# Five woven blocks, halved first groups, high parts multiplied first and warm-up matmuls in a graph layer on one core

### Which function is being tuned?

```python
agg = relu((adj @ x) @ W_agg)
s = sigmoid(w)[:, None]
y = x + s * agg + (1 - s) * x
out = (y - mean(y)) / sqrt(var(y) + 1e-5)     # over the 128 features of each row
```

### What was edited?

Five blocks are woven instead of three, so each load of x serves five groups; y has six banks, and the four result tiles of the second product move into two banks (those of the last block into four different ones). Ends come 11 groups apart where they were 12. The first 40 groups are still loaded whole, and split by ScalarE and VectorE in two halves each, where only the first group was. A group's products are no longer taken chunk by chunk: all products with the high part come first and wait for the high part alone, then those with the low part. Twelve matmuls on a tile of ones run before the first group. ScalarE does a small Copy at the start; the loads of the gate and of W_agg, and the Sigmoid, come later.

```diff
--- before.py
+++ after.py
@@ -34,12 +34,12 @@
 
 
 
-WOVEN = 3
+WOVEN = 5
 WOVEN_GROUPS = WOVEN * GROUPS
 ORDER = [(n % WOVEN, n // WOVEN) for n in range(WOVEN_GROUPS)] + \
         [(b, g) for b in range(WOVEN, BLOCKS) for g in range(GROUPS)]
 
-BANKS = 4
+BANKS = 6
 
 
 
@@ -48,13 +48,18 @@
 HALF_TILES = TILES // 2
 
 
+HALVED = 40
+
+WARM_UPS = 12
+
+
 X_SLOTS = 4
 
 
 Steps = namedtuple("Steps", "copy product gate mix stats root invert normalize store")
 AT = Steps(copy=0, product=0, gate=4, mix=5, stats=6, root=8, invert=9, normalize=10, store=11)
 
-SPACING = 12
+SPACING = 11
 
 
 End = namedtuple("End", "b parity bank begins")
@@ -88,6 +93,7 @@
 LAST_BANK = bank_of(LAST)
 
 HALF_BANKS = (bank_of(LAST - 3), bank_of(LAST - 2))
+SPARE_BANKS = (bank_of(LAST - 5), bank_of(LAST - 4))
 
 
 def build(nc, adj_groups, x_rows, gate_w, w_agg, out_rows):
@@ -133,10 +139,15 @@
 
         y_acc = psum("y_acc", [D, BANKS, BLOCK])
 
-        agg = psum("agg", [P, TILES, BLOCK])
+
+        agg = psum("agg", [P, TILES, BLOCK // 2])
+        last_agg = [agg[:, 0, 0:D], y_acc[:, SPARE_BANKS[0], 0:D],
+                    agg[:, 2, 0:D], y_acc[:, SPARE_BANKS[1], 0:D]]
 
         adj_landed = [semaphore(f"adj_landed{s}") for s in range(SLOTS)]
         first_piece_landed = semaphore("first_piece_landed")
+        ones_ready = semaphore("ones_ready")
+        warmed_up = semaphore("warmed_up")
         last_piece_landed = semaphore("last_piece_landed")
         x_landed = [semaphore(f"x_landed{s}") for s in range(X_SLOTS)]
         weights_landed = semaphore("weights_landed")
@@ -214,6 +225,9 @@
                 if n == 0:
                     load_pieces(0, 0, first_piece_landed)
                     continue
+                if n == HALVED:
+                    sp.dma_start(gate_logits[:, :, :], gate_w).then_inc(logits_landed, 16)
+                    sp.dma_start(weights[:, :], w_agg).then_inc(weights_landed, 16)
                 if n >= SLOTS:
                     free_slot(n // SLOTS, n % SLOTS)
                 load(n // SLOTS, n % SLOTS)
@@ -276,7 +290,8 @@
                   .then_inc(y_copied, TILES)
 
             def gate_tile(b, parity, t):
-                nc.scalar.activation(rows[parity][:, t, :], agg[:, t, 0:D], ACT.Relu,
+                source = last_agg[t] if b == LAST else agg[:, t, 0:D]
+                nc.scalar.activation(rows[parity][:, t, :], source, ACT.Relu,
                                      scale=gate[:, b, t:t + 1]).then_inc(gated_ready, 1)
 
             def gate_agg(b, parity, has_stored=True):
@@ -339,18 +354,18 @@
                     split_group(s, g, True, in_pieces=last and g >= GROUPS - RING,
                                 early=last_piece_landed if last and g == GROUPS - 1 else None)
 
-            act.dma_start(gate_logits[:, :, :], gate_w).then_inc(logits_landed, 16)
-            act.dma_start(weights[:, :], w_agg).then_inc(weights_landed, 16)
+
+            act.wait_ge(eps_ready, 1)
+            nc.scalar.activation(std[:, 0:1], eps[:, 0:1], ACT.Copy)
             for n, (b, g) in enumerate(ORDER[:WOVEN_GROUPS]):
                 if b == 0:
                     split_x_high(g)
-                split_group(n // GROUPS, n % GROUPS, n >= RING, in_pieces=n == 0,
+                split_group(n // GROUPS, n % GROUPS, n >= RING, in_pieces=n < HALVED,
                             early=first_piece_landed if n == 0 else None)
-                if n == RING:
+                if n == WOVEN_GROUPS - 1:
                     act.wait_ge(logits_landed, 16)
                     nc.scalar.activation(gate[:, :, :], gate_logits[:, :, :], ACT.Sigmoid)\
                       .then_inc(gate_ready, 1)
-            act.wait_ge(eps_ready, 1)
             act.wait_ge(gate_ready, 1)
 
             for s in range(WOVEN, LAST):
@@ -494,10 +509,14 @@
                     split_group(s, g, in_pieces=last and g >= GROUPS - RING)
 
             nc.vector.memset(eps[:, :], EPS).then_inc(eps_ready, 1)
+
+            nc.vector.memset(adj_low[:, RING - 1, 0:BLOCK].bitcast(F32), 1.0).then_inc(ones_ready, 1)
             for n, (b, g) in enumerate(ORDER[:WOVEN_GROUPS]):
                 if b == 0:
                     split_x_low(g)
-                split_group(n // GROUPS, n % GROUPS, in_pieces=n == 0)
+                if n == RING - 1:
+                    dve.wait_ge(warmed_up, 1)
+                split_group(n // GROUPS, n % GROUPS, in_pieces=n < HALVED)
             dve.wait_ge(gate_ready, 1)
             nc.vector.tensor_scalar(keep[:, :, :], gate[:, :, :], -1.0, 2.0,
                                     ALU.mult, ALU.add).then_inc(keep_ready, 1)
@@ -522,9 +541,9 @@
         @block.tensor
         def _(pe):
 
-            def second_product(first, end):
+            def second_product(first, end, last=False):
                 for t in range(first, end):
-                    nc.tensor.matmul(agg[:, t, 0:D], y_t[:, t, :], weights[:, :],
+                    nc.tensor.matmul(last_agg[t] if last else agg[:, t, 0:D], y_t[:, t, :], weights[:, :],
                                      start=True, stop=True).then_inc(agg_ready, 1)
 
 
@@ -537,18 +556,31 @@
                     pe.wait_ge(gated_ready, TILES * b)
                 second_product(0, TILES)
 
-            def multiply(s, g, chunk_group, bank, stop_at=CHUNKS):
-                for c in range(GROUP_CHUNKS):
-                    chunk = chunk_group * GROUP_CHUNKS + c
-                    if c % EDGE == 0:
-                        pe.wait_ge(low_ready, CHUNKS * s + GROUP_CHUNKS * g + c + EDGE)
-                    part = slice(c * BLOCK, (c + 1) * BLOCK)
-                    for n, (x_part, adj_part) in enumerate(
-                            ((x_high, adj_high), (x_high, adj_low), (x_low, adj_high))):
-                        last = nc.tensor.matmul(y_acc[:, bank, :], x_part[:, chunk, :],
-                                                adj_part[:, g % RING, part],
-                                                start=(chunk == 0 and n == 0),
-                                                stop=(chunk == stop_at - 1 and n == 2))
+            def multiply(s, g, chunk_group, bank, stop_at=CHUNKS, size=GROUP_CHUNKS, with_x=False):
+
+                before = CHUNKS * s + GROUP_CHUNKS * g
+                x_before = GROUP_CHUNKS * chunk_group
+                pieces = [range(c, c + size) for c in range(0, GROUP_CHUNKS, size)]
+
+                def product(c, x_part, adj_part, start=False, stop=False):
+                    return nc.tensor.matmul(y_acc[:, bank, :], x_part[:, x_before + c, :],
+                                            adj_part[:, g % RING, c * BLOCK:(c + 1) * BLOCK],
+                                            start=start, stop=stop)
+
+                if with_x:
+                    pe.wait_ge(x_high_ready, x_before + GROUP_CHUNKS)
+                for piece in pieces:
+                    pe.wait_ge(high_ready, before + piece.stop)
+                    for c in piece:
+                        product(c, x_high, adj_high, start=x_before + c == 0)
+                    if with_x:
+                        pe.wait_ge(x_low_ready, x_before + GROUP_CHUNKS)
+                    for c in piece:
+                        product(c, x_low, adj_high)
+                for piece in pieces:
+                    pe.wait_ge(low_ready, before + piece.stop)
+                    for c in piece:
+                        last = product(c, x_high, adj_low, stop=x_before + c == stop_at - 1)
                 last.then_inc(group_used, 1)
 
             def stream(s, bank, ends, groups=GROUPS):
@@ -560,7 +592,8 @@
                     for b, _, _, begins in ends:
                         if g == begins + AT.product:
                             end_block(b, b > 0)
-                    multiply(s, g, g, bank, stop_at=groups * GROUP_CHUNKS)
+                    multiply(s, g, g, bank, stop_at=groups * GROUP_CHUNKS,
+                             size=EDGE if s == LAST and g >= GROUPS - RING else GROUP_CHUNKS)
 
             def multiply_halves(s):
                 groups = range(GROUPS - HALVED_ROWS, GROUPS)
@@ -574,7 +607,7 @@
 
                                 pe.wait_ge(half_summed, 1)
                                 pe.wait_ge(gated_ready, TILES * s)
-                                second_product(0, HALF_TILES)
+                                second_product(0, HALF_TILES, last=True)
                             part = slice(c * BLOCK + half * HALF, c * BLOCK + (half + 1) * HALF)
                             for n, (x_part, adj_part) in enumerate(
                                     ((x_high, adj_high), (x_high, adj_low), (x_low, adj_high))):
@@ -585,10 +618,15 @@
                                     stop=(chunk == CHUNKS - 1 and n == 2))
                     last.then_inc(half_used, 1)
 
+            pe.wait_ge(ones_ready, 1)
+            for n in range(WARM_UPS):
+                warm = nc.tensor.matmul(agg[:, 0:2, :].rearrange("p t d -> p (t d)"),
```

(11 more changed lines are left out.)

### What does the profiler show before the change?

How to read it: one execution, slowest core, us unless ns; L and a number is a source line. 1 busy time by engine, 2 the same in 40 slices (tenths; PEclk the granted TensorE clock), 3 DMA queues, 4 the chain that set the end, 5 groups by cost and what they waited for, 6 DMA issues and landing times.

```text
span 731.4 us, 9102 instructions
## 1 busy us (share of the span) xinstructions
PE 716.0 (98%) x3224; PEld 593.3 (81%) x3224; DVE 637.9 (87%) x577; ACT 553.5 (76%) x440; POOL 50.7 (7%) x20
## 2 busy tenths in 40 slices
PE   5999999999999999999999999999999999999996
PEld 4778888788888888888888888888888888888885
DVE  5988999998989888999898888898888989889885
ACT  5877777878787877778787877777787777877773
POOL 0000000010101010110101010010100101010010
PEclk9999999999999999999999999999999999999998
DMA  8999999999999999999999999999999999999920
GB/s 359 417 419 417 420 417 419 422 420 422 421 421 418 411 361 401 347 411 379 386 378 383 386 391 374 423 356 406 358 386 417 348 408 372 378 404 369 408 116 26
DMA packets 42231, 277.47 MB, mean 379 GB/s; under 512 B 4816, under 2 KB 5200, under 8 KB 9680
## 3 DMA queue, kind: packets, MB, share of 16 engines
q1 hardware_dynamic: 39744, 272.91, 93.3%
q10 hardware_dynamic: 2448, 4.03, 1.5%
HBM read 272.73 MB, written 4.19 MB: 379 GB/s over the span
## 4 chain that ended last, share of the span: by engine, by line
PE 81%; DMA 14%; DVE 2%; ACT 2%; SPq 1%; issue 0%; DVEq 0%; ACTq 0%
PE y_acc L548 78%; DMA adj_raw<-adj_groups 14%; DVE adj_low L377 2%; PE agg L527 2%; ACT adj_high L246 2%; PE y_acc L581 1%; SPq L193 0%; SPq L208 0%; DVE x_stage L403 0%; ACT x_stage L307 0%; DVE y_t L400 0%; SPq L199 0%; SPq L201 0%; DVE stats L422 0%; ACT x_stage L279 0%
## 5 line engine op out<-in xcount | busy, mean ns | idle before, releaser
L377 DVE TENSOR_TENSOR adj_low<-adj_raw,adj_high 128x2048 fp32r<-128x2048 f32 (+1 forms) x261 | 580.8, 2251 | 77.2 <-ACT adj_high L246 76.5
L246 ACT ACTIVATE adj_high<-adj_raw 128x2048 fp32r<-128x2048 f32 (+1 forms) x261 | 489.9, 1884 | 148.9 <-PE y_acc L548 116.5
L548 PE MATMUL y_acc<-adj_high,x_high 128*128 128x512 f32 x1016 | 398.4, 392 | 9.3 <-DVE adj_low L377 9.2
L548 PE MATMUL y_acc<-adj_low,x_high 128*128 128x512 f32 x1016 | 396.4, 390 | 0.0
L548 PE MATMUL y_acc<-adj_high,x_low 128*128 128x512 f32 x1016 | 396.3, 390 | 0.0
L548 PEld LDWEIGHTS y_acc<-adj_high,x_high 128*128 128x128 f32 x1016 | 191.3, 188 | 51.5 <-issue 10.8
L548 PEld LDWEIGHTS y_acc<-adj_high,x_low 128*128 128x128 f32 x1016 | 191.3, 188 | 40.0
L548 PEld LDWEIGHTS y_acc<-adj_low,x_high 128*128 128x128 f32 x1016 | 191.3, 188 | 38.9
L611 POOL TENSOR_TENSOR residual<-x_high,x_low 128x512 f32<-128x512 f32 x16 | 50.5, 3156 | 651.8 <-DVE rows L403 275.7
L307 ACT ACTIVATE rows<-rows,shift,rstd 128x128 f32<-128x128 f32 x32 | 13.2, 484 | 7.3 <-DVE shift L465 7.3
L527 PEld LDWEIGHTS agg<-weights,y_t 128*128 128x128 f32 x128 | 16.7, 191 | 1.9 <-DVE y_t L400 0.7
(11 more groups left out here) (27 smaller groups left out, 56.8 us busy)
## 6 DMA issues: line engine op xcount, KB each, us to landing
adj_raw<-adj_groups SPq DMA_DIRECT2D x254, 1024.0 KB, 7.8
x_stage<-x_rows SPq DMA_DIRECT2D x16, 256.0 KB, 17.1
adj_raw<-adj_groups SPq DMA_DIRECT2D x4, 512.0 KB, 5.5
out_rows<-rows ACTq DMA_DIRECT2D x8, 256.0 KB, 7.2
out_rows<-x_stage ACTq DMA_DIRECT2D x7, 256.0 KB, 7.0
out_rows<-x_stage SPq DMA_DIRECT2D x2, 128.0 KB, 1.7
weights<-w_agg ACTq DMA_DIRECT2D x1, 64.0 KB, 4.7
gate_logits<-gate_w ACTq DMA_DIRECT2D x1, 32.0 KB, 3.1
```

The costliest lines, as they stand in the source:

```text
L246: nc.scalar.activation(adj_high[:, ring_slot, part], adj_raw[:, slot, part], ACT.Copy).then_inc(high_ready, end - first)
L377: nc.vector.tensor_tensor(adj_low[:, g % RING, part], adj_raw[:, g % SLOTS, part], adj_high[:, g % RING, part].bitcast(F32), ALU.subtract)\
L548: last = nc.tensor.matmul(y_acc[:, bank, :], x_part[:, chunk, :], adj_part[:, g % RING, part], start=(chunk == 0 and n == 0), stop=(chunk ...
```

### How fast was the old version?

| what | value |
|---|---|
| time, median of three | 733.23 us |
| the profiled execution's own time | 733.16 us |
| its span | 731.4 us |
| TensorE products busy | 716.0 us (98%) |
| VectorE busy | 637.9 us (87%) |
| ScalarE busy | 553.5 us (76%) |
| GpSimd busy | 50.7 us (7%) |
| DMA, mean over the span | 379 GB/s |
| TensorE waiting for a low part (adj_low) | 9.2 us in 4 waits, the longest 8.4 us |

### What did the forecast say?

The prediction took TensorE to bound the kernel and won time from an earlier gapless start and closed gaps: 733.2 - 3.0 - 0.75, about 729.4 us, with 727.8 to 731.6 us as the range.

### Did it help?

The kernel now needs 0.64% less time.

The changed kernel takes 728.56 us (median of four runs, 728.3 to 729.21) against 733.24 us beside it: ratio 0.9936, 95% interval 0.9924 to 0.9948, so 4.7 us faster. The profiled execution's own time is 728.3 us, its span 726.4 us, 5.0 us shorter than before.

The account below looks back on a forecast made before the run.

Parts of the forecast that it names:

- an earlier gapless start: Second group at the kernel's start: halved splits, low products last, equal a gapless start at 10.95 instead of 13.98 us, 3.0 us won.
- gaps in the weave: TensorE's idle stretches of 0.3 and 0.45 us should close, as groups with x come every fifth time, not every third.
- TensorE bounds the kernel: Whole kernel before: between 20 and 240 us TensorE idles only 0.3 and 0.45 us, products start 0.23 us apart.
- A warm TensorE alone would win nothing: Start of the kernel before: earlier first-group products do not help the end, since TensorE waits for the second group anyhow.
- Contention on VectorE: Groups with x: 2.85 us instead of 2.67 would lose 5 us over 40 groups, about 734.5 us; chance of slower 0.07.

### Why was the prediction right, and where a step was off?

The prediction said 729.4 us, 3.8 us faster, from two terms: 3.0 us for an earlier gapless start (the time from which TensorE would run without a pause) and 0.75 us for gaps in the weave, the stretch in which the blocks take turns. Measured were 728.56 us and 4.7 us.

**The main cause.** Two limits stood one behind the other, almost equally late. One is the latency of the start: how long after landing the second group (1 MB of the adjacency matrix) is through its splits and products. The other is the loads while blocks are woven: with three, each group brings 1.05 MB and a third of 0.26 MB of x, 1.14 MB, which at TensorE's 2.72 us a group asks for 418 GB/s, and 418 to 419 GB/s is what the windows show. With five it is 1.10 MB and 405 GB/s. The change moves both: of the 5.0 us by which the span is shorter 3.0 us come from the earlier start and 1.9 us from the weave behind it, where stalls fell from 2.2 to 0.5 us. With the start's two parts undone (old order of products, whole splits) and five woven blocks kept, the kernel took 732.65 us; with three woven blocks and the new start kept, 732.38 us; before it was 733.2 us, with both 728.56 us. By these medians each alone gains 0.6 to 0.9 us, together 4.7 us. The chain of waits from 100 to 140 us shows which limit rules: 86% of it were loads in the kernel before and 90% with three woven blocks and the new start, and it was TensorE without a break in every kernel with five.

**An earlier gapless start is worth 3.0 us, from 13.98 to 10.95 us.** Right in size: the third group starts at 13.66 us, 2.72 us of a group without a stall earlier is 10.94 us, and VectorE's last half low part was ready near 10.67 + 2.42 = 13.1 us as said (13.2). Order and halves each matter: with the order of products alone undone the kernel took 729.96 us, with the halves alone undone 729.78 us.

**Five woven blocks close gaps of 0.75 us, to be added to the start.** This step failed twice. The gaps were read from idle time, 0.3 and 0.45 us, but a product's record of 0.39 us covers stalls of up to 0.16 us at starts 0.23 us apart; by starts they were 2.2 us, and 0.5 us were left after. And the terms do not simply add: with the new start and three woven blocks the stalls grew to 3.4 us, so that in that trace 1.2 of the 2.2 us by which the start was earlier (11.79 for 13.98 us) were lost again. That TensorE bounds the kernel before, as the prediction opens, held only from 136 us on; up to there the chain of waits runs mostly through loads. The page before held the sign, a chain that was DMA for 14% of the span, and the prediction did not use it. That it still came within 0.8 us is in part luck: both terms were in the change, and the undersized one was the smaller.

**A warm TensorE alone would win nothing.** That was said of the kernel before, where no run tried it. To the changed kernel it does not carry over: without warm-ups the time was 729.9 us, 1.3 us more, since the first group then ran at 0.43 us a product and kept TensorE until 12.79 us, while the second group's first half was ready at 11.21 us. The intervals of the two ratios overlap (0.9938 to 0.9964 and 0.9924 to 0.9948), so the loss rests on the trace as much as on the medians. 512 columns in 0.43 us are 1.2 GHz, the lower of the two clocks; the granted clock from 7 to 13 us reads 1.00 all the same, so the starts have to be read. The Trainium skill, "TensorE: Matmul & The Clock Gate", section "Wait — 56ns, not 53.3ns?", puts products of 512 columns at 426.7 ns cold: the trace agrees with 0.43 us.

**Contention on VectorE as the strongest way to a slower kernel.** It did not come: halved low parts took 4.84 us for two groups, 2.42 each. One case of it is in the traces: a subtraction that started 0.14 us after GpSimd's first residual took 3.29 instead of 2.29 us, at 132.62 us before, where its group made TensorE wait at 136.06 us, and again 3.27 us at 207.43 us after, where TensorE had groups ahead and did not wait. The Trainium skill, "SBUF — State Buffer", section "Who interferes with whom", says that a VectorE instruction with two SBUF inputs contends with a GpSimd instruction that reads SBUF; the subtraction is of this kind, and the trace agrees with 1.0 us for an overlap of 1.1 us. Which of the two loses differs: at each of the other 15 residuals, before and after, the subtraction started 0.16 us ahead of GpSimd and took 2.28 or 2.29 us, and it was GpSimd's instruction that took 3.28 us instead of 1.28 us.

**What stays open.** That lighter loads remove the stalls was tried with x brought to 64 of 128 partitions, and that slowed the loads (372 instead of 419 GB/s) and the kernel by 6.0 us; the lost rate, less the bytes not asked for, is worth 6.2 us by an estimate from these rates, so the loads had next to no slack there, but the gain from fewer bytes by itself is not shown, and five woven blocks also spread the splits of x over more groups. How much of the 3.1 us between the two halves' gains and 4.7 us lies in the two limits is open as well: in the traces of the two halves the second group had landed and was taken up at 10.44 us (start undone) and 10.36 us (three woven blocks), against 9.62 us before and 9.51 us in the changed kernel. With the start undone the traced span was 1.5 us shorter than before although the group came 0.8 us later, so at an equal landing five woven blocks alone would gain some 2.3 us (an estimate from this one trace), not 0.6. The 11-apart ends, the early table load and the later loads of the gate were not run alone; in the traces the tail kept its 13.1 us.

### What carries over to other kernels?

Before adding up two gains, ask the chain of waits of the stretch behind the first one what rules there: if it is another limit that stands just as late, part of the first gain is spent on waiting, and only both together count in full. Read stalls of a pipelined engine from the distance of starts, not from idle time. A warm-up paid here once the data no longer held the first work back.

### What did the runs show of the hardware that was not expected?

Loads of x to 64 of the 128 partitions, half the bytes, made the load stream slower: 372 instead of 419 GB/s from 60 to 100 us, with the DMA engines' busy share at 1.02 in both. The Trainium skill, "SBUF — State Buffer", section "Door 1: The DMA port swizzle (why `[64,N]` ≈ `[32,N]`)", says that partitions 0 to 63 reach only 8 of 16 ports; the lower rate agrees, the ports themselves no run here shows.

With the same first loads, the second group was taken up at 9.51, 9.65, 10.15, 10.44 and 11.26 us in five traces of kernels with five woven blocks. With the start undone twelve runs spread over 730.69 to 733.71 us, where 23 runs of the kernel before spread over 732.96 to 733.88 us. The landing may be the cause, but only one of the twelve was traced, and 3.0 us are more than the 1.75 us between these landings. So 1 us between two single traces says little here.
